# First attention: in six units of the loop one pair of maxima tiles is read by ScalarE and VectorE together

## The diff under test

In the units 3, 5, 7, 9, 11 and 13 the last two maxima tiles (6 and 7, the two key halves of one query tile) are handled as one pair. Let A and B be the products with the first and the second half of the keys. GpSimd makes negated queries once per such unit (two instructions), and TensorE adds the product of the negated queries with the second half of the keys to tile 6, so that it holds A-B; this is two matmuls more. ScalarE writes the positive part of A-B to SBUF in two instructions, ahead of the exponentials of step 7 (`exceed_shared`). VectorE takes no reduction of tile 6; it adds B to the positive part and reduces the sum, which is max(A, B), in two instructions of 512 columns, straight into `neg_top` (`shared_maximum`), and `maximum` joins three tiles instead of four in these units. PSUM banks, their order, and the order of all other instructions stay.

```diff
--- before.py
+++ after.py
@@ -35,6 +35,9 @@
 HEAD = 2 * HELPED
 M_AHEAD = 16
 TAIL = STEPS - M_AHEAD
+
+SHARED_UNITS = (3, 5, 7, 9, 11, 13)
+SHARED_TILES = [TILES * u + 6 for u in SHARED_UNITS]
 SHIFT_0 = 11
 STACK_3_AFTER, COPY_LAST = 6, 3
 V_AFTER = {2: (0,), 4: (1,), 7: (2,), 8: (3,), 11: (4,), 12: (5,), 13: (6,), 14: (7,)}
@@ -94,6 +97,11 @@
 for _user in USERS:
     BEFORE[_user[0:3]] = LAST_USER.get(_user[3])
     LAST_USER[_user[3]] = _user[0:3]
+
+
+def reads_until(b):
+
+    return sum(n not in SHARED_TILES and n - 1 not in SHARED_TILES for n in range(HEAD, b + 1))
 
 
 def shift_bank(u):
@@ -150,6 +158,7 @@
         neg_top = sb("neg_top", [P, 2, 4, 2])
         m_over = sb("m_over", [P, 2, 2, 512])
         k_minus = sb("k_minus", [P, 512], BF16)
+        neg_q = sb("neg_q", [P, len(SHARED_UNITS), P], BF16)
         m_top = sb("m_top", [P, HELPED, 2])
         shift16 = sb("shift16", [P, 2, 2, 4], BF16)
         shiftT = sb("shiftT", [16, P], BF16)
@@ -215,7 +224,11 @@
             if user is None:
                 return (("m_over", HEAD), ("m_helped", HEAD - 2), ("m_helped", HEAD), ("shiftT_sb", 1))[bank // 2]
             kind, n, part = user
-            return {"max": ("m_read", n - HEAD + 1), "s": ("e_done", 2 * n + part + 1), "shift": ("shiftT_sb", n + 1),
+            if kind == "max" and n in SHARED_TILES:
+                return "m_over", 2 * (HELPED + SHARED_TILES.index(n)) + part + 1
+            if kind == "max" and n - 1 in SHARED_TILES:
+                return "m_helped", 2 * (HELPED + SHARED_TILES.index(n - 1)) + part + 1
+            return {"max": ("m_read", reads_until(n)), "s": ("e_done", 2 * n + part + 1), "shift": ("shiftT_sb", n + 1),
                     "turn": ("o_read", 2 * n + part + 1)}[kind]
 
         def banks_free(pe, *users):
@@ -349,6 +362,16 @@
                     g.tensor_tensor(o_all[:, :, 3 * n + s, :, :], o_split[:, :, at:at + DH].rearrange("p (t a) c -> p t a c", a=2),
                                     o_inv[:, :, s:s + 1].rearrange("p (t a) c -> p t a c", a=2).broadcast_to([P, TILES, 2, DH]), ALU.mult).then_inc(z["o_all"], 1)
 
+            def negative_queries(n):
+                pair, qc = divmod(SHARED_UNITS[n], 2)
+                g.wait_ge(z["stack1_rest"] if pair == 1 else z[f"stacks_ld{pair % 3}"], 32 if pair == 1 else stacks_in(pair))
+                g.wait_ge(z["shift16_done"], 2 * (SHARED_UNITS[n] - 1))
+                q0 = 512 * qc + 3 * P
+                for a in range(2):
+                    rows = slice(HALF_ARRAY * a, HALF_ARRAY * a + HEAD_ROWS)
+                    g.tensor_scalar(neg_q[rows, n, :], q_stack[rows, pair, q0:q0 + P], -1.0, None, ALU.mult).then_inc(z["k_minus"], 1)
+                    g.wait_ge(z["k_minus"], 2 * n + a + 2)
+
             def steps():
                 yield from after.prepare(g)
                 yield from experts_after.prepare(g, early_raw)
@@ -360,6 +383,8 @@
             for u in range(UNITS):
                 if u + 2 < UNITS:
                     shift(u + 1)
+                if u + 3 in SHARED_UNITS:
+                    negative_queries(SHARED_UNITS.index(u + 3))
                 if u - 2 in TURNS[0:2]:
                     normalise(u - 2)
                 for _ in range(PREPARE if u >= PREPARE_FROM else 0):
@@ -439,6 +464,14 @@
                     act.wait_ge(z["m_helped"], 2 * (n - 1))
                 for a in range(2):
                     nc.scalar.activation(m_over[:, n % 2, a, :], m_slot(2 * n)[:, a, :], ACT.Relu).then_inc(z["m_over"], 1)
+
+            def exceed_shared(k):
+
+                n, b = HELPED + k, SHARED_TILES[k]
+                act.wait_ge(z["m_ready"], b + 1)
+                act.wait_ge(z["m_helped"], 2 * (n - 1))
+                for a in range(2):
+                    nc.scalar.activation(m_over[:, n % 2, a, :], m_slot(b)[:, a, :], ACT.Relu).then_inc(z["m_over"], 1)
 
             def shift_out(u):
                 act.wait_ge(z["shiftT_ps"], u + 1)
@@ -478,6 +511,8 @@
                     shift_out(u + 1)
                 if u - 1 in TURNS[0:2] and kt in (O_TURN_AT, O_TURN_AT + 1):
                     o_copy(u - 1, kt - O_TURN_AT)
+                if i + M_AHEAD - 1 in SHARED_TILES:
+                    exceed_shared(SHARED_TILES.index(i + M_AHEAD - 1))
                 act.wait_ge(z["s_ready"], i + 1)
                 if i >= E_RING:
                     act.wait_ge(z["pv_done"], i - E_RING + 1)
@@ -549,10 +584,25 @@
                     v.wait_ge(z["m_helped"], 2 * TILES)
                     v.tensor_scalar(neg_top[:, 1], m_top[:, 4:8, :], -1.0, None, ALU.mult).then_inc(z["final"], 1)
                     return
-                v.wait_ge(z["m_read"], TILES * (u + 1) - 2 * HELPED)
+                tiles = 4
+                if u in SHARED_UNITS:
+                    tiles = 3
+                    v.wait_ge(z["m_helped"], 2 * (HELPED + SHARED_UNITS.index(u)) + 2)
+                v.wait_ge(z["m_read"], reads_until(TILES * (u + 1) - 1))
                 if u >= 2:
                     v.wait_ge(z["shift16_done"], 2 * (u - 1))
-                v.tensor_tensor(neg_top[:, u % 2], neg_parts[:, u % M_RING, :, 0, :], neg_parts[:, u % M_RING, :, 1, :], ALU.min).then_inc(z["final"], 1)
+                v.tensor_tensor(neg_top[:, u % 2, 0:tiles], neg_parts[:, u % M_RING, 0:tiles, 0, :], neg_parts[:, u % M_RING, 0:tiles, 1, :], ALU.min).then_inc(z["final"], 1)
+
+            def shared_maximum(k):
+
+                n, b, u = HELPED + k, SHARED_TILES[k], SHARED_UNITS[k]
+                v.wait_ge(z["m_ready"], b + 2)
+                v.wait_ge(z["shift16_done"], 2 * (u - 1))
+                for a in range(2):
+                    v.wait_ge(z["m_over"], 2 * n + a + 1)
+                    both = m_over[:, n % 2, a, :]
+                    v.tensor_tensor_reduce(out=both, in0=m_slot(b + 1)[:, a, :], in1=both, scale=-1.0, scalar=3.0e38, op0=ALU.add, op1=ALU.min,
+                                           accum_out=neg_top[:, u % 2, 3, a:a + 1]).then_inc(z["m_helped"], 1)
 
             def invert(u):
                 n = TURNS.index(u)
@@ -578,6 +628,15 @@
                 if n in (3, 7):
                     maximum(n // 4)
             for b in range(2 * HELPED, STEPS):
+                if b in SHARED_TILES:
+                    continue
+                if b - 1 in SHARED_TILES:
+                    shared_maximum(SHARED_TILES.index(b - 1))
+                    for step, u in extras.get(b - 1, ()):
+                        step(u)
+                    for step, u in extras.get(b, ()):
+                        step(u)
+                    continue
                 v.wait_ge(z["m_ready"], b + 1)
                 if b >= TILES * M_RING:
                     v.wait_ge(z["final"], b // TILES - M_RING + 1)
@@ -720,8 +779,10 @@
                     pe.wait_ge(z["stack1_rest"], 32)
                 m_free(pe, b)
                 q0 = 512 * qc + P * tile
-                less = b < 2 * HELPED and c == 0
-                if less:
+                less = b < 2 * HELPED and c == 0 or b in SHARED_TILES
+                if b in SHARED_TILES:
+                    pe.wait_ge(z["k_minus"], 2 * SHARED_TILES.index(b) + 3)
+                elif less:
                     pe.wait_ge(z["k_minus"], 1)
                 for a in range(2):
                     rows = slice(HALF_ARRAY * a, HALF_ARRAY * a + HEAD_ROWS)
@@ -730,7 +791,10 @@
 
                     for a in range(2):
                         rows = slice(HALF_ARRAY * a, HALF_ARRAY * a + HEAD_ROWS)
-                        m = mm(m_slot(b)[:, a, :], q_stack[rows, pair, q0:q0 + P], k_minus[rows, :], start=False, stop=True)
+                        if b in SHARED_TILES:
+                            m = mm(m_slot(b)[:, a, :], neg_q[rows, SHARED_TILES.index(b), :], k_stack[rows, pair, 512:1024], start=False, stop=True)
+                        else:
+                            m = mm(m_slot(b)[:, a, :], q_stack[rows, pair, q0:q0 + P], k_minus[rows, :], start=False, stop=True)
                 m.then_inc(z["m_ready"], 1)
 
             def scores(i):
```

## The computation

```python
B, S, D, H = 2, 1024, 128, 16; dh = 8          # first layer
q = (x @ Wq + bq).reshape(b, s, h, dh); k = ...; v = ...
scores = einsum('bihd,bjhd->bhij', q, k) * dh**-0.5 * lam[None, :, None, None]
attn = softmax(scores, axis=-1)                 # exp(s - max_j s) / sum
out = einsum('bhij,bjhd->bihd', attn, v)
# then a group norm over (positions, dh), @ Wo + bo, residual and layer norm,
# then a windowed attention, 32 gated experts and the last layer norm
```

## Where the time went without the edit

| | before |
|---|---|
| median of 3 runs | 274.54 us |
| profiled execution | 274.73 us |
| its span on the slowest core | 272.9 us |
| PE busy | 259.1 us (95%) |
| DVE busy | 217.0 us (80%) |
| ACT busy | 207.9 us (76%) |
| POOL busy | 71.3 us (26%) |

### Its profile

How to read it: one execution, slowest core, us unless ns; L and a number is a source line. 1 busy time by engine, 2 the same in 40 slices (tenths; PEclk the granted TensorE clock), 3 DMA queues, 4 the chain that set the end, 5 groups by cost and what they waited for, 6 DMA issues and landing times.

```text
span 272.9 us, 6733 instructions; the slowest of 8 cores (269.1 to 272.9 us)
## 1 busy us (share of the span) xinstructions
PE 259.1 (95%) x2452; PEld 123.0 (45%) x2452; DVE 217.0 (80%) x436; ACT 207.9 (76%) x458; POOL 71.3 (26%) x129
## 2 busy tenths in 40 slices
PE   7999999999989999999999999999998999999991
PEld 2433332222223232222222333355666887899990
DVE  0648899999989999999999992136996728988762
ACT  2757699999989999999999999922599936755410
POOL 8041000000030432343033130004677402622001
PEclk9999999999999999999999999999999999999999
DMA  5374115335665100000000000000840000389400
GB/s 153 110 242 158 58 33 163 83 116 136 189 186 148 22 4 1 3 0 4 3 1 2 1 3 2 4 2 3 223 143 2 4 1 2 41 232 279 112 0 19
DMA packets 19976, 19.72 MB, mean 72 GB/s; under 512 B 2996, under 2 KB 17028, under 8 KB 19940
## 3 DMA queue, kind: packets, MB, share of 16 engines
q1 hardware_dynamic: 19224, 18.83, 25.1%
q10 hardware_dynamic: 720, 0.46, 0.7%
HBM read 15.64 MB, written 3.31 MB: 69 GB/s over the span
## 4 chain that ended last, share of the span: by engine, by line
PE 70%; issue 11%; DVE 6%; ACT 6%; DMA 3%; POOL 1%; SPq 0%; POOLq 0%; DVEq 0%; ACTq 0%
PE ps L772 22%; PE ps L751 13%; PE ps L728 9%; PE ps L685 3%; PE ps_w L1356 2%; ACT e_ring L486 2%; PE ps L693 2%; PE ps_w L1303 2%; PE ps_e L1778 2%; DMA q_stack<-shiftT 2%; DMA w_attn<-in_w_attn 2%; PE ps_w L1322 1%; PE ps_w L1373 1%; ACT probs L1144 1%; PE ps_e L1761 1%
## 5 line engine op out<-in xcount | busy, mean ns | idle before, releaser
L585 DVE TENSOR_REDUCE neg_parts<-ps 128x2 f32<-128x1024 f32 x112 | 128.6, 1215 | 2.9 <-PE ps L728 2.8
L486 ACT ACTIVATE e_ring<-ps 128x512 f32<-128x512 f32 x224 | 121.6, 595 | 7.8 <-PE ps L751 5.9
L772 PE MATMUL ps<-e_ring,v_stage 128*32 128x256 f32 x1024 | 81.2, 391 | 0.8 <-ACT o_raw L454 0.8
L751 PE MATMUL ps<-q_stack,k_stack 50*128 50x512 bf16 x256 | 49.7, 386 | 1.4 <-DMA q_stack<-shiftT 1.1
L728 PE MATMUL ps<-k_stack,q_stack 48*128 48x512 bf16 x256 | 48.5, 379 | 0.9 <-ACT m_over L441 0.5
L772 PEld LDWEIGHTS ps<-e_ring,v_stage 128*32 128x32 f32 x1024 | 20.5, 108 | 42.6 <-ACT e_ring L486 30.7
L751 PEld LDWEIGHTS ps<-q_stack,k_stack 50*128 50x128 bf16 x256 | 12.3, 92 | 52.1 <-DVE neg_parts L585 28.8
L339 POOL CAST shift<-neg_top 128x8 bf16<-128x8 f32 x15 | 2.8, 189 | 106.7 <-DVE neg_top L555 97.0
L1612 ACT ACTIVATE silu<-ps_e 128x256 f32<-128x256 f32 x32 | 12.3, 384 | 14.7 <-PE ps_e L1765 14.5
L1761 PE MATMUL ps_e<-h2T_hi,w_hi 128*128 128x256 f32 x48 | 17.7, 368 | 0.0
L728 PEld LDWEIGHTS ps<-k_stack,q_stack 48*128 48x128 bf16 x256 | 14.2, 93 | 7.3 <-issue 1.7
(11 more groups left out here) (227 smaller groups left out, 375.3 us busy)
## 6 DMA issues: line engine op xcount, KB each, us to landing
w_raw<-in_L_ffn_W_up SPq DMA_DIRECT2D x6, 512.0 KB, 7.8
share_all<-share_rows SPq DMA_DIRECT2D x6, 512.0 KB, 6.0
w_down<-in_L_ffn_W_down SPq DMA_DIRECT2D x4, 512.0 KB, 4.9
qk_rows<-parts SPq DMA_DIRECT2D x4, 384.0 KB, 3.1
k_stack<-qk_rows SPq DMA_DIRECT2D x14, 96.0 KB
q_stack<-qk_rows SPq DMA_DIRECT2D x12, 96.0 KB
qk_rows<-parts SPq DMA_DIRECT2D x4, 256.0 KB, 3.3
parts<-in_L_ffn_W_up SPq DMA_DIRECT2D x4, 256.0 KB, 5.7
```

The costliest lines, as they stand in the source:

```text
L486: nc.scalar.activation(e_ring[:, i % E_RING, a, :], ps[:, BANK_OF["s", i, a], :], ACT.Exp).then_inc(z["e_done"], 1)
L585: v.tensor_reduce(neg_parts[:].rearrange("p r t c a -> p (r t c) a")[:, at, :], m_slot(b), AX.X, ALU.max, negate=True).then_inc(z["m_read" ...
L751: m = mm(ps[:, bank, :], k_stack[rows, pair, kt * P:(kt + 1) * P], q_stack[rows, pair, 512 * qc:512 * qc + 512], start=True, stop=True)
L772: m = mm(ps[row:row + 32, bank, at:at + 256].rearrange("p (t q) -> p t q", t=2), v_stage[:, kt, 2 * V_ORDER.index(pair) + a, :], e, start= ...
```

## Expected

The prediction took VectorE to bound the loop: 0.9 us lost per shared unit, perhaps 0.2 caught up, so 6 x 0.7 gives 4.2 us on 274.5; it forecast 278.6 us, range 274.5 to 282.

## Timing with the edit

Slower: a run takes 3.5% more time than it did.

The changed kernel takes 284.11 us (283.54 to 284.25) beside 274.25 us for the kernel before: a ratio of 1.0351, 95% interval 1.0318 to 1.0384, or 9.9 us slower. The profiled execution has a span of 282.2 us against 272.9. The ratios leave out two slow executions with a lower granted clock on some cores, one of the ten of the kernel with four more matmuls (297.59 us) and one of the nineteen of the kernel before that ran beside the experiments (277.87 us).

What follows compares the result with a forecast made beforehand.

Steps and rivals of the forecast that it cites:

- the right event: Step 6 of a shared unit: VectorE waits for the positive part, made behind the exponentials; scores of step 7 wait too.
- the time at which the banks come free: Banks of tile 6, needed by the scores of step 7: free after the second positive part, at 2.4 us.
- ScalarE's work fits by itself and its order doesn't: Shared unit: 0.97 us more keeps ScalarE near 8.9 us, under 9.3; but the positive part comes behind step 6's exponentials.
- the period of a step is set by VectorE: In the loop: VectorE's reductions follow without a gap, at a pitch of 1.11 to 1.13 us.
- the prediction's way to 269 us: Shared units: ScalarE's waits absorb the positive parts, VectorE's 1.04 us comes through nearly whole, 6 x 0.9; faster: chance 0.14.
- The sum that followed from it: Per shared unit: VectorE's next reduction ends at 4.2 us, where it would have ended at 3.3; 0.9 us lost.
- Little is caught up, perhaps 0.2 us a unit.: Other steps of a unit: VectorE has no slack there, so perhaps 0.2 us of the 0.9 us lost is recovered.
- The two extra matmuls hide in TensorE's waits mostly.: TensorE in each shared unit: the two added matmuls mostly fit into its waits; no separate cost was given.

## Afterwards

### Why the prediction was wrong

It forecast slower, for the right event, but 278.6 us with a range up to 282.0 where 284.1 was measured: 4.1 us of loss forecast (4.2 by its own sum), 9.9 found.

**The main cause.** In six units the scores of step 7 need the two PSUM banks of maxima tile 6, and ScalarE reads that tile only behind both exponentials of step 6. TensorE, which sets the pace of the loop, stops for it, and those scores start 2.55 us after the last ones instead of 1.11: 1.44 us lost in each unit. The two added matmuls cost 0.22 us more. With ScalarE's two instructions put alone into the old kernel at that place, and the scores waiting for them, the kernel took 285.1 us, a ratio of 1.038. With the positive part moved ahead of the exponentials of step 6 the changed kernel took 278.5 us, 3.8 us over the old one.

**Near: the time at which the banks come free.** The prediction said that ScalarE's work fits by itself and its order doesn't. It put the end of the second positive part, and with it the scores of step 7, 2.4 us after the start of the scores of step 6. The trace shows 91.02 - 88.47 = 2.55 us, and ScalarE idle for 0.49 us behind its added work, where 0.4 was forecast.

**The step that failed: "the period of a step is set by VectorE".** It was read from the even pitch of the reductions and from a releaser on the row of weight loads. But the matmuls of the kernel before, in one step from scores to scores, fill it without idle time:

```profile
104.25 0.39 PE L751 MATMUL ps<-q_stack,k_stack 50*128 50x512 bf16 x2
...
104.48 0.38 PE L728 MATMUL ps<-k_stack,q_stack 48*128 48x512 bf16 x2
...
104.79 0.64 PE L772 MATMUL ps<-e_ring,v_stage 128*32 128x256 f32 x8
...
105.36 0.39 PE L751 MATMUL ps<-q_stack,k_stack 50*128 50x512 bf16 x2
```

That is 0.23 us for the scores, 0.31 for the maxima and 0.57 for the values, 1.11 us in all. From 60 to 165 us the scores wait for VectorE twice, 0.3 us together, and no other matmul waits for it (us in total, times, longest):

```profile
PE ps L751 <- DVE neg_parts L585: 0.3, 2, 0.2
```

VectorE's work per unit happens to be as long: both take 9.13 us (the prediction had 9.3). With 0.8 to 1 us less work on VectorE in each of the six units (it read half of the last two tiles) the kernel stayed at a ratio of 0.9999 (0.9967 to 1.0030), and the stretch from the first to the last scores, on the core where it is shortest, was the same 144.58 us. So the saving of the change, about 1 us a unit, could bring nothing even without a single new wait, and the prediction's way to 269 us, by which that saving comes through, had no ground. The Trainium skill, page "Perfetto Trace Analysis", section "Identifying the Most-Contended Engine", warns that TensorE's busy share is a poor measure of how near it is to its peak. Here it was nonetheless a hint, though a weak one: 130.78 us busy of the 133.00 from 32 to 165 us before the change, against 129.12 of VectorE. The run with less work on VectorE decided it.

**The sum that followed from it.** The prediction had the scores of step 7 at 2.4 instead of 1.11 us, 1.3 us late, and then counted only 0.9 us, the lateness of VectorE's next reduction, after crediting it with the shorter pair. As TensorE sets the pace, its stop counts whole: 1.44 us. VectorE's own times were also too short. It idled 2.65 us in front of the pair and not 1.9, as it was done with the tile before 0.47 us earlier than the prediction placed it, and the positive part reached it about 0.3 us later.

**"Little is caught up, perhaps 0.2 us a unit."** Nothing is: the step behind the stop is 1.11 us again, which is TensorE's own work, and no shorter.

**"The two extra matmuls hide in TensorE's waits mostly."** They don't, as there are hardly any such waits. The step with them takes 1.33 us. Four extra ones in the old kernel made it 1.9 us slower (1.2 to 2.6), where hidden ones would have cost nothing.

Corrected, the sum is 6 x (1.44 + 0.22) = 10.0 us. Not run: other banks for the scores of step 7, so that ScalarE's late read would hold nothing up.

### What to carry to other kernels

Where two engines are equally long per step, find the one that sets the pace before pricing a shift of work: lay the starts of TensorE's groups side by side, and if they fill the period with no idle time on the matmul row, relief of the other engine is worth nothing and each added matmul is paid whole. When a buffer gets a new reader on another engine, price the place of that read in the engine's order, not its length: a bank whose reader stood behind 1.1 us of exponentials stopped TensorE for 1.4 us, and moving the read ahead of them gave back 6 of the 10 us.

### What the runs showed of the hardware

- A wait shown on the row of weight loads need not be a stop of the matmuls. In the timeline of the kernel with less work on VectorE the loads of the scores wait the same 0.41 us whether the releaser named is VectorE or none (`issue`), at an unchanged period of 1.10 to 1.11 us:

```profile
66.87 0.10 PEld L755 LDWEIGHTS ps<-q_stack,k_stack 50*128 50x128 bf16 x2 [0.41 <-DVE neg_parts L589]
67.98 0.10 PEld L755 LDWEIGHTS ps<-q_stack,k_stack 50*128 50x128 bf16 x2 [0.41 <-DVE neg_parts L589]
69.08 0.10 PEld L755 LDWEIGHTS ps<-q_stack,k_stack 50*128 50x128 bf16 x2 [0.41 <-issue]
70.19 0.10 PEld L755 LDWEIGHTS ps<-q_stack,k_stack 50*128 50x128 bf16 x2 [0.41 <-issue]
```

- Two matmuls of 48 rows by 512 columns on different halves of the array take 0.22 us of TensorE's time together (87.37 to 87.59 us in the changed kernel), though each record is 0.38 us long, at a granted clock of 1.00 (the level of 2.4 GHz) from 85 to 93 us.
- Two ScalarE instructions back to back take 1.08 us where each record is 0.595, an overlap of 0.11 us. The Trainium skill, page "ScalarE: Activation LUTs", section "What ACT_TABLE_LOAD costs", states about 93 ns of overlap; the trace is near it. Two such instructions for the positive part took 1.15 us reading SBUF against 1.09 reading PSUM.
- With ScalarE's two instructions alone in the old kernel, TensorE stood for 1.52 us in each of six units. On six of the eight cores its granted clock then fell behind one or two of these stops: on core 0 it was 0.50 (the level of 1.2 GHz) from 50.0 to 52.0 us, behind the stop that ended at 48.33, and two steps took 1.55 and 1.99 us instead of 1.11. In the changed kernel, with stops of 1.38 us, no core shows such a step.
